# Mixer projections of an 8-core mixer and mixture-of-experts kernel: plain fp32 products in place of split operands in three passes

### What is the reference?

```python
def mixer(x, Wz, bz, Wh, bh):                       # x: 16 x 1024 x 256, fp32
    z = sigmoid(einsum('bsd,de->bse', x, Wz) + bz)
    h_tilde = einsum('bsd,de->bse', x, Wh) + bh
    return scan_along_s(a=1 - z, b=z * h_tilde)     # h[s] = a[s] * h[s-1] + b[s]

x = x + layernorm(mixer(layernorm(x), Wz, bz, Wh, bh))
# dispatch attention to 16 slots, 16 experts of 256 -> 1024 -> 256, combining attention:
x = x + layernorm(moe(layernorm(x), ...))
```

### What does the change do?

The tokens and the two weight matrices are no longer split into a high and a low fp32r part. The transposed tokens are kept once in fp32, one half of the features by ScalarE and the other by VectorE, and each product of three fp32r passes becomes one fp32 product that reads the weights as they were loaded. An unused tensor keeps the layout of SBUF as it was.

```diff
-        ("nT_hi", [P, 2, C, HS], F32R), ("nT_lo", [P, 2, C, HS], F32R), ("n", [P, 2, HT, D], F32),
+        ("nT", [P, 2, C, HS], F32), ("n", [P, 2, HT, D], F32),
...
-        ("wz_hi", [P, C, D], F32R), ("wz_lo", [P, C, D], F32R), ("wh_hi", [P, C, D], F32R), ("wh_lo", [P, C, D], F32R),
+        ("unused", [P, 3 * 1024], F32),
...
     @block.scalar
-            def keep_hi(u):
+            def keep_nT(u):
                 act.wait_ge(sem.tn_done, u + 1)
                 if u >= 2:
                     act.wait_ge(sem.hh_done, 2 * u - 2)
-                a.activation(t.nT_hi[:, u % 2], ps[:, TN[u]:TN[u] + C, :], ACT.Copy).then_inc(sem.tn_hi, 1)
+                a.activation(t.nT[:, u % 2, 0], ps[:, TN[u], :], ACT.Copy).then_inc(sem.tn_act, 1)
...
-            a.activation(t.wz_hi[:, :, :], wz, ACT.Copy)
-            a.activation(t.wh_hi[:, :, :], wh, ACT.Copy).then_inc(sem.w_hi, 1)
...
     @block.vector
-            def keep_lo(u):
-                dve.wait_ge(sem.tn_hi, u + 1)
-                v.tensor_tensor(t.nT_lo[:, u % 2], ps[:, TN[u]:TN[u] + C, :], t.nT_hi[:, u % 2], ALU.subtract) \
-                    .then_inc(sem.tn_lo, 1)
+            def keep_nT(u):
+                dve.wait_ge(sem.tn_done, u + 1)
+                if u >= 2:
+                    dve.wait_ge(sem.hh_done, 2 * u - 2)
+                v.tensor_copy(t.nT[:, u % 2, 1], ps[:, TN[u] + 1, :]).then_inc(sem.tn_dve, 1)
...
-            dve.wait_ge(sem.w_hi, 1)
-            v.tensor_tensor(t.wz_lo[:, :, :], wz, t.wz_hi[:, :, :], ALU.subtract)
-            v.tensor_tensor(t.wh_lo[:, :, :], wh, t.wh_hi[:, :, :], ALU.subtract).then_inc(sem.w_lo, 1)
             stats_x(1)
-            keep_lo(0)
+            keep_nT(0)
...
     @block.tensor
             def projection(u, e, *last_uses):
-                pe.wait_ge(sem.tn_lo, u + 1)
+                free(kept_n(u + 1))
                 free(last_uses)
...
-                        last = three_passes(nc, ps[:, PROJ[u][e] + k, :], hi[:, c, e * P:(e + 1) * P],
-                                            lo[:, c, e * P:(e + 1) * P], t.nT_hi[:, u % 2, c], t.nT_lo[:, u % 2, c],
-                                            c == 0, c == C - 1)
+                        last = mm(ps[:, PROJ[u][e] + k, :], w[:, c, e * P:(e + 1) * P], t.nT[:, u % 2, c],
+                                  start=(c == 0), stop=(c == C - 1))
...
-            pe.wait_ge(sem.w_lo, 1)
             projection(0, 0)
```

More of the change, by code:

```diff
@@ L59 @@
 x_loaded0 x_loaded1 x_loaded2 x_loaded3 y_ready w_loaded slot_loaded x1_ready x1_last ident_built zeroed consts_built
[L60 to L69, removed]
+x_var x_pow tn_done n_pool h_var h_pow h_norm x1_var x1_pow x1_norm hh_done z_done b_made h_scanned z_sig a_sig
+n2_ready t2_done s_done t2_act shift_made ptr_done p_made u_half p_kept0 nbz_made tn_act tn_dve mk_done c_kept n_dve
+th_done t2_dve s_min mn_made sum_made p_scaled u_done p_kept1 qT_done qT_kept qb_built mk_kept sel_built ht_zeroed
+bias_loaded comb_loaded stored bqp_zeroed o_var o_pow k_kept kbA_made y_done kbB_zeroed kbB_made v_kept vb_made g_made
+pA_pool oc_pow ug_done hg_made ug_biased ug_silu yt_done y_kept mA_done mA_act sA_sub eA_made mB_done sT_done cB_kept
+sT_kept sB_sub eB_made pt_done oc_done pt_kept ao_zeroed sq_made ao_done ao_kept pick_made o_done o_kept o_step o_ln
+ot_done ht_kept ot_kept bqp_made crow_zeroed hgt_made o2_made mA_dve sA_done mxA_made smA_made k_done v_done cA_done
+cA_hi cA_kept mB_kept cB_done sB_done mx_made sm_made pA_dve nv_done nv_kept up0 down0 up1 down1 up2 down2 up3 down3
+up4 down4 u_up gate0 gate1 gate2 gate3 gate4 stats_step oc_squared oc_mean x1_added wo_step wo_centred pB_dve pB_pool
 """
@@ L384, in _ @@
             a.activation(t.nbz[:, :], bz, ACT.Copy, scale=-1.0).then_inc(sem.nbz_made, 1)
-            a.activation(t.wz_hi[:, :, :], wz, ACT.Copy)
-            a.activation(t.wh_hi[:, :, :], wh, ACT.Copy).then_inc(sem.w_hi, 1)
             act.wait_ge(sem.nbz_made, 1)
-            keep_hi(0)
+            keep_nT(0)
             gates(0, [0])
-            keep_hi(1)
+            keep_nT(1)
             gates(0, [1])
-            keep_hi(2)
+            keep_nT(2)
             gates(1)
-            keep_hi(3)
+            keep_nT(3)
             act.wait_ge(sem.mk_done, 1)
@@ L554, in _ @@
             recurrence(0, [0])
-            keep_lo(1)
+            keep_nT(1)
             recurrence(0, [1])
-            keep_lo(2)
+            keep_nT(2)
             recurrence(1, [0])
@@ L560, in _ @@
             recurrence(1, [1])
-            keep_lo(3)
+            keep_nT(3)
             dve.wait_ge(sem.mk_done, 1)
@@ L607, in gated, with kept_n @@
                 return ((sem.a_sig, n), (sem.b_made, n))
+            def kept_n(n):
+                return ((sem.tn_act, n), (sem.tn_dve, n))
             def kept2(n):
@@ L624, in projection @@
             def projection(u, e, *last_uses):
-                pe.wait_ge(sem.tn_lo, u + 1)
+                free(kept_n(u + 1))
                 free(last_uses)
-                for k, (hi, lo, done) in enumerate(((t.wz_hi, t.wz_lo, sem.z_done), (t.wh_hi, t.wh_lo, sem.hh_done))):
+                for k, (w, done) in enumerate(((wz, sem.z_done), (wh, sem.hh_done))):
                     for c in range(C):
-                        last = three_passes(nc, ps[:, PROJ[u][e] + k, :], hi[:, c, e * P:(e + 1) * P],
-                                            lo[:, c, e * P:(e + 1) * P], t.nT_hi[:, u % 2, c], t.nT_lo[:, u % 2, c],
-                                            c == 0, c == C - 1)
+                        last = mm(ps[:, PROJ[u][e] + k, :], w[:, c, e * P:(e + 1) * P], t.nT[:, u % 2, c],
+                                  start=(c == 0), stop=(c == C - 1))
                     last.then_inc(done, 1)
@@ L693, in _ @@
             projection(0, 1)
-            transposed_x(2, (sem.tn_lo, 2))
+            transposed_x(2, *kept_n(2))
             projection(1, 0, *gated(1))
-            tokens_of_h(0, (sem.tn_lo, 3))
+            tokens_of_h(0, *kept_n(3))
             projection(1, 1, *gated(2))
@@ L708, in _ @@
             projection(2, 1, (sem.mk_kept, 1), (sem.c_kept, 1))
-            tokens_of_h(1, (sem.tn_lo, 4))
+            tokens_of_h(1, *kept_n(4))
             projection(3, 0, *gated(5))
```

### Where does the old version spend its time?

The page is one execution under the profiler, slowest core; times in us unless marked ns, Lnnn a source line. Parts: engine busy times, 40 slices in busy tenths (PEclk is TensorE's granted clock), DMA queues, the critical chain, the costliest instruction groups (busy, mean ns, idle before and its releaser), DMA issues.

```text
span 288.1 us, 4539 instructions; the slowest of 8 cores (284.9 to 288.1 us)
## 1 busy us (share of the span) xinstructions
PE 212.4 (74%) x1562; PEld 150.2 (52%) x1562; DVE 140.4 (49%) x347; ACT 75.1 (26%) x154; POOL 49.2 (17%) x84
## 2 busy tenths in 40 slices
PE   0449997666886895669977778669988858947791
PEld 0438885523436772346545445348566628336681
DVE  1498879996527224345522221121355465078743
ACT  0405475456365100032000000010100043113451
POOL 2157052572100001100000000002000000103642
PEclk9999999759899997599999999995899995595998
DMA  6999991000998005089999999999999400000033
GB/s 176 322 348 348 332 326 34 1 1 6 265 299 306 2 0 200 22 282 308 314 328 342 354 340 345 348 341 349 345 342 315 151 0 3 0 0 1 2 146 146
DMA packets 9286, 58.27 MB, mean 202 GB/s; under 512 B 1040, under 2 KB 1040, under 8 KB 2864
## 3 DMA queue, kind: packets, MB, share of 16 engines
q1 hardware_dynamic: 9264, 57.99, 60.0%
HBM read 55.89 MB, written 2.10 MB: 201 GB/s over the span
## 4 chain that ended last, share of the span: by engine, by line
PE 30%; DVE 12%; DMA 9%; issue 5%; ACT 4%; DVEq 1%; POOL 0%; POOLq 0%; ACTq 0%; SPq 0%
DMA expert_slot<-experts 9%; PE ps L1223 8%; PE ps L1355 4%; PE ps L1424 4%; PE ps L1238 3%; PE ps L1323 3%; PE ps L1255 2%; DVE slots_sg L1013 2%; PE ps L1305 2%; ACT slots_sg L875 2%; DVE slots_hg L1019 2%; DVE slots_hgT L1024 1%; DVE slots_p L786 1%; PE ps L1203 1%; PE ps L1247 1%
## 5 line engine op out<-in xcount | busy, mean ns | idle before, releaser
L1223 PE MATMUL ps<-expert_slot,slots_hT 128*32 128x256 f32 x512 | 33.9, 404 | 3.5 <-DMA expert_slot<-experts 3.1
L875 ACT ACTIVATE slots_sg<-slots_sg 128x512 f32<-128x512 f32 x16 | 10.1, 630 | 96.9 <-DVE slots_sg L1013 96.9
L1013 DVE TENSOR_TENSOR slots_sg<-ps,slots_bias 128x512 f32<-128x512 f32 x16 | 11.0, 689 | 45.3 <-PE ps L1223 45.3
L1238 PE MATMUL ps<-expert_slot,slots_hgT 128*32 128x256 f32 x256 | 17.2, 383 | 19.0 <-DVE slots_hgT L1024 19.0
L1355 PE MATMUL ps<-both_n2T,keep_ident 128*128 128x256 f32 x98 | 26.7, 415 | 0.0
L1223 PEld LDWEIGHTS ps<-expert_slot,slots_hT 128*32 128x32 f32 x512 | 17.3, 116 | 17.4 <-issue 11.0
L655 PE MATMUL ps<-both_n2T,dispatch_mk 128*128 128x512 f32 x32 | 18.0, 714 | 7.6 <-DVE both_n2T L496 4.9
L1355 PEld LDWEIGHTS ps<-both_n2T,keep_ident 128*128 128x128 f32 x98 | 18.6, 201 | 7.5 <-issue 5.4
L1238 PEld LDWEIGHTS ps<-expert_slot,slots_hgT 128*32 128x32 f32 x256 | 8.3, 109 | 26.3 <-issue 24.3
L1424 PE MATMUL ps<-expert_slot 128*128 128x256 f32 x64 | 15.7, 396 | 0.0
L655 PEld LDWEIGHTS ps<-both_n2T,dispatch_mk 128*128 128x128 f32 x32 | 7.0, 229 | 16.2 <-issue 16.2
(11 more groups left out here) (181 smaller groups left out, 379.2 us busy)
## 6 DMA issues: line engine op xcount, KB each, us to landing
expert_slot<-experts SPq DMA_DIRECT2D x48, 1024.0 KB, 22.0
both_xt<-x SPq DMA_DIRECT2D x4, 512.0 KB, 11.5
out<-both_xt SPq DMA_DIRECT2D x8, 256.0 KB, 2.4
keep_comb_w<-comb_w SPq DMA_DIRECT2D x1, 1155.0 KB, 7.1
dispatch_w<-mix_w SPq DMA_DIRECT2D x1, 1044.0 KB, 9.3
keep_slot_w<-slot_w SPq DMA_DIRECT2D x1, 794.0 KB, 32.1
slots_bias<-expert_bias SPq DMA_DIRECT2D x1, 256.0 KB, 3.9
keep_rows<-slot_rows SPq DMA_DIRECT2D x1, 128.0 KB, 30.9
```

The costliest lines, as they stand in the source:

```text
L875: a.activation(t.sg[:, q], t.sg[:, q], ACT.Silu).then_inc(sem.ug_silu, 1)
L1013: v.tensor_tensor(t.sg[:, q], ps[:, UG + q, :], t.bias[:, :], ALU.add).then_inc(sem.ug_biased, 1)
L1223: last = mm(ps[ROWS * j:ROWS * (j + 1), UG + q, n * D:(n + 1) * D], t.hT[:, c, e * ROWS:(e + 1) * ROWS], w[:, c, j * D:(j + 1) * D], start ...
L1238: last = mm(ps[ROWS * j:ROWS * (j + 1), YE, 0:D], t.hgT[:, q, n * 32:(n + 1) * 32], w2[k][:, n], start=(e == 0 and n < 4), stop=(e == E - ...
```

### What were the times without the change?

| | |
|---|---|
| median of 3 runs | 288.8 us (288.64 to 289.62) |
| the profiled execution: its own time, its span | 289.66 us, 288.1 us |
| spans of the 8 cores | 284.9 to 288.1 us |
| busy share of PE, DVE, ACT, POOL over the span | 74%, 49%, 26%, 17% |
| PE busy in 20:30, 30:40, 40:50, 50:60 us | 9.99, 10.00, 8.55, 4.71 us |
| DVE busy in the same stretches | 8.92, 7.70, 8.76, 9.09 us |

### What was predicted before the run?

TensorE was taken as the limit to about 42 us, then VectorE. Products cost 4.8 us, the start gave 2.9 and waits 0.5; VectorE took up the sixth projection at 43.0, not 43.17 us: 0.2 us less, 288.6 us, range 286.6 to 290.9.

### What happened to the run time?

The kernel now needs 0.74% more time.

The kernel with the change takes 291.89 us (median of 7 runs; 290.93 to 292.16 for those with all cores undisturbed), the kernel before 289.06 us (7 runs). The medians are 2.8 us apart. The ratio of the undisturbed runs is 1.0074, with a 95% interval of 1.0051 to 1.0096: 2.1 us slower, 1.5 to 2.8. In part of the executions the cores of a die ran at a lower granted clock and took longer, so undisturbed runs alone are compared, and where there are few of them, the mean span of the undisturbed cores (granted clock 0.895 or more; 0.875 or more for the kernel with one pass, whose clock is lower throughout) is given.

The account below looks back on a forecast made before the run.

Parts of the forecast that it names:

- the prices of the instructions: Projections on TensorE: 0.227 us per fp32r pass, 0.68 us per product of three, 0.88 us per fp32 product.
- where the cost passes from TensorE to VectorE: Projections and recurrences: TensorE is the limit up to about 42 us, VectorE from there on.
- the last of the eight projections: End of the projections on TensorE: 2.4 us later, but VectorE is busy until then.
- the earlier start pays for the longer products: Sixth projection: ends near 42.9 us against 42.1 us; VectorE takes it up at 43.0 us, not 43.17 us.
- The start: First projection: starts near 15.3 us, not 18.17 us, without weight remainders and with a shorter token copy; gains 2.9 us.
- The six projections: TensorE up to the third half's last recurrence: each projection grows from 2.7 to 3.5 us, the six by 4.8 us.
- Shorter copies: Later token copies: VectorE and ScalarE save 0.55 and 0.4 us per copy, taking about 0.5 us of TensorE's waits.
- The terms as given: Sum for the sixth projection's end: 42.1 us before, 4.8 us growth, 2.9 and 0.5 us gains, stated as near 42.9 us.
- the last gates: Way to slower: last half's gates, 1.3 us later, reach the norms, 290.1 us; slower by over 0.3% had chance 0.30.

Follow-up runs that it names:

- the kernel with one pass: Changed kernel with one fp32r pass per product, tokens and weights rounded once, instead of the fp32 product; 287.77 and 287.99 us, ratio 0.9937 to the kernel before.

### Why was the prediction wrong?

The prediction forecast no change: 288.6 us, 0.2 us below the 288.8 us then known for the kernel before, in a range of 286.6 to 290.9 us. The kernel took 291.9 us against 289.1 us, 2.1 us more by the ratio of the undisturbed runs.

**The main cause of the outcome is the fp32 product on TensorE.** It costs 0.87 us where three fp32r passes cost 0.68 us. With that product put alone into the kernel before, its cores ran 4.2 us longer (290.2 against 286.0 us mean span); with everything of the change but the product, the kernel was 0.4% faster (ratio 0.996, 0.9941 to 0.9979). The loss is that of the product, less what the removed remainders and shorter copies give back.

**Right: the prices of the instructions and where the cost passes from TensorE to VectorE.** The prediction took 0.88 us per fp32 product from the matmuls of the slots' scores; it measured 0.87 us. It expected the last of the eight projections 2.4 us later and VectorE's recurrences not to wait for it. It ended 3.0 us later (51.0 against 48.0 us, mean of the cores), and the delay of the last recurrence, 0.90 us, is that of the third half sequence's last one (42.59 to 43.46 us), which waits for the sixth projection.

**The step that failed: that the earlier start pays for the longer products, so that the sixth projection ends only 0.8 us later and VectorE takes up the recurrence behind it 0.2 us earlier.** On the mean of the cores the sixth projection ended 1.6 us later (43.12 against 41.52 us), and the recurrence started 0.9 us later. Four terms of that sum were off:

- The start was to give 2.9 us and gave 2.0 us (17.46 to 15.42 us). The old start of 18.17 us came from the slowest core. On all eight cores of the kernel before, the first projection started 7.35 us after ScalarE could take up the weights, because VectorE's remainders of the weights waited for them, and that was at 10.82 us on this core and at 9.4 to 10.7 us on the others. With the change it started 4.8 to 6.0 us after, so what the removed remainders gave back was largest where the weights came last. The new start was forecast near 15.3 us, close to the 15.42 us of the mean; on the slowest core it was 15.94 us, 2.2 us earlier than before.
- The six projections were to grow by 4.8 us. From the start of the first to the end of the sixth it was 24.1 us before and 27.7 us after, so they grew by 3.6 us with everything between them. At the full rate a projection of three passes took 2.8 to 3.0 us up to the next instruction, not 2.7 us, since the first step in it is 0.32 us and not 0.227 us; the one of fp32 products took 3.44 us.
- Shorter copies were to take 0.5 us of TensorE's waits. In the kernel before, TensorE had no wait from 18 to 48 us, so there was nothing to take. With the tokens kept once and three passes left, the stretch of the fourth to the sixth projection, transposes included, took 11.33 us against 11.39 us.
- The terms as given, 42.1 + 4.8 - 2.9 - 0.5 us, make 43.5 us for the end of the sixth projection, and not the 42.9 us that the prediction went on with. With the change VectorE also takes the result up 0.34 us after that end, and not 0.1 us.

That the 42.9 us stand near the measured mean of 43.1 us is luck: the sum began from the slowest core, on which the sixth projection ended at 42.06 us before and at 44.12 us with the change.

**A second term was seen but left out of the sum: the last gates.** The prediction named, as a way to slower (290.1 us), that the last gates would be made 1.3 us later and reach the chain of norms. They ran 3.1 us later on the slowest core (51.10 against 47.98 us). ScalarE makes the normed hidden state behind them, GpSimd's residual sum starts 0.5 us later against VectorE's last scan, and the scan takes 3.03 us in place of 2.49 us. With the gates moved behind the normed state, the scan took 2.49 us again; how much of the 0.5 us reaches the end of the kernel is open.

**The rest was not forecast, and its cause is not shown.** Of the 2.6 us between the mean spans of the two profiled executions, 0.9 us is the later recurrence, 0.5 us the scan, 0.3 us comes between the scan's end and the last residual sum, 0.4 us from there to the slot phase, and 0.4 us behind its start. Of the 0.4 us before the slot phase the traces show the form. The second set of score products takes 5.37 us on some cores and 3.67 us on others, and the granted clock from 70 to 80 us is 0.83 on one of the first kind and 1.00 on one of the second (in part of that set the clock is at its lower level, 1.2 GHz, and not at 2.4 GHz). The cores of the long form were two of eight in the kernel before and four of eight with the change; two more cores of 1.7 us make 0.4 us on the mean. Core 3 of the changed kernel, then core 0:

```profile
71.27 5.37 PE L645 MATMUL ps<-both_n2T,dispatch_mk 128*128 128x512 f32 x8 [2.66 <-ACT dispatch_y L338]
```

```profile
70.44 3.67 PE L645 MATMUL ps<-both_n2T,dispatch_mk 128*128 128x512 f32 x8 [2.66 <-ACT dispatch_y L338]
```

The long form was on one of four undisturbed cores with the product put alone into the kernel before, on one of six with the tokens kept once and three passes, and on three of eight with one pass. Whether the change makes it more frequent, or one execution each was too few to tell, is open.

### What carries over to other kernels?

Before splitting or joining passes, price one product of each kind from the steps between matmul starts, and ask which engine waits for which in the busiest stretch: here 0.19 us more per product cost 4 us of mean span, and 0.45 us less than three passes gave 0.7 us, since with the short copies three passes stand near the point where TensorE stops being the limit. In a kernel on several cores, read the start that a term is measured against on more than the slowest core: here its weights landed late, and what the change gives back there the others don't have. Add the terms up once more before they are turned into a time, and compare a forecast with the same core it was read from. A way to slower that follows from the sum's own terms, as the later gates did from the longer projections, belongs into the sum and not beside it.

### What did the runs show of the hardware?

VectorE's scan, whose inputs are in SBUF, stands still while a sum of GpSimd that began before it runs. The scans with no such sum ahead of them took 1.22 to 1.29 us. In four kernels the last scan ended 1.08 to 1.09 us after GpSimd's sum did, however long before it the sum had begun: 55.33 after 54.25 us before, 57.19 after 56.10 us with the change, 53.21 after 52.13 us with the tokens kept once alone, 56.60 after 55.51 us with the gates later. An earlier scan of the same cores shows it too. Kernel before, then changed kernel:

```profile
39.75 2.41 POOL L226 TENSOR_TENSOR both_xt<-both_xt,dispatch_y 128x1024 f32<-128x1024 f32 x1 [2.17 <-ACT dispatch_y L346]
...
41.36 1.89 DVE L472 TENSOR_TENSOR_SCAN dispatch_hT<-dispatch_a,dispatch_hT 128x512 f32<-128x512 f32 x1 [0.17 <-DVE dispatch_hT L465]
```

```profile
39.97 2.35 POOL L218 TENSOR_TENSOR both_xt<-both_xt,dispatch_y 128x1024 f32<-128x1024 f32 x1 [2.30 <-ACT dispatch_y L338]
...
41.95 1.45 DVE L463 TENSOR_TENSOR_SCAN dispatch_hT<-dispatch_a,dispatch_hT 128x512 f32<-128x512 f32 x1 [0.17 <-DVE dispatch_hT L456]
```

They end at 43.25 and 43.40 us, 1.07 to 1.08 us after the sum's end again. Where the scan begins first, GpSimd is the one that waits. In the changed kernel:

```profile
19.55 2.16 POOL L271 TENSOR_SCALAR dispatch_n<-both_xt,dispatch_x_v,dispatch_x_r 128x256 f32<-128x256 f32 x4 [0.24 <-POOL dispatch_x_r L263]
...
23.32 1.23 DVE L463 TENSOR_TENSOR_SCAN dispatch_hT<-dispatch_a,dispatch_hT 128x512 f32<-128x512 f32 x1 [0.17 <-DVE dispatch_hT L456]
23.33 3.18 POOL L271 TENSOR_SCALAR dispatch_n<-both_xt,dispatch_x_v,dispatch_x_r 128x256 f32<-128x256 f32 x4 [0.43 <-PE ps L606]
```

The same four instructions of GpSimd took 1.0 us more when the first of them began 0.01 us behind a scan: that one took 1.57 us, up to 0.36 us after the scan's end, and the others 0.55 us. The Trainium skill, "SBUF — State Buffer", section "Who interferes with whom", says that a VectorE instruction with two SBUF inputs contends with a GpSimd instruction that reads SBUF, and that the later one to issue is blocked until the first is done; these traces agree, with those ends. So the price is set by when GpSimd's operation starts against the scan, and a delay of 0.5 us of it cost 0.54 us.

TensorE ran at half its rate at the start of the projections, though the granted clock of the profile reads 1.00 there, from 10 to 20 us and from 20 to 30 us, in both kernels. This is the first of these stretches in the changed kernel:

```profile
10.00:20.00 10.00, 7.36 (x21) 5.16 (x22) 7.76 (x32) 2.29 (x4) 5.52 (x8) 1.00 1.02 320
```

On the slowest core of the kernel before, fp32r passes started 0.43 us apart up to 22.57 us, and 0.23 us apart from 22.96 us on. With the change, fp32 instructions started 0.85 us apart up to 21.20 us, and 0.43 us apart from 21.68 us on, so that the first projection took 6.33 us and the next 3.60 us. The slow stretch so began with the projections and moved forward with them: it was 4.4 us long before and 5.3 us with the change. The transposes behind the first projection began only 1.1 us earlier (22.11 against 23.19 us) where that projection had started 2.2 us earlier, because it took 6.2 us up to them and not 5.0 us.
